# Constant products on TensorE in the waits of a fused attention and expert block

**Profile.** One profiled execution on the slowest core, in us unless ns is written; L12 is line 12 of the kernel. 1 busy time (PEld: TensorE's weight loads), 2 busy tenths in 40 slices (PEclk: granted clock), 3 DMA queues, 4 the chain that ended last, 5 costly groups with the idle time before them and its releaser, 6 DMA issues.

```text
span 475.2 us, 7382 instructions
## 1 busy us (share of the span) xinstructions
PE 366.9 (77%) x2368; PEld 133.2 (28%) x2368; DVE 299.3 (63%) x902; ACT 308.8 (65%) x389; POOL 196.6 (41%) x190
## 2 busy tenths in 40 slices
PE   3379899899899899899999999520126896888750
PEld 2213223223233233232233222100015553443330
DVE  4836758859859859859769554679986562441010
ACT  1179998999999999999998999325603342323220
POOL 5724215325324334334235102010007688888754
PEclk9969999999999999999999999855555999888895
DMA  4563303223233233133123200131002355554422
GB/s 113 152 232 83 98 1 100 61 80 89 60 88 82 57 102 80 50 108 83 46 81 87 70 25 1 46 98 59 1 0 78 106 116 104 106 96 75 87 22 22
DMA packets 41023, 36.16 MB, mean 76 GB/s; under 512 B 4460, under 2 KB 38540, under 8 KB 40724
## 3 DMA queue, kind: packets, MB, share of 16 engines
q1 hardware_dynamic: 34836, 29.20, 21.5%
q0 software_dynamic: 6144, 6.43, 8.2%
HBM read 14.33 MB, written 8.54 MB: 48 GB/s over the span
## 4 chain that ended last, share of the span: by engine, by line
PE 39%; DVE 20%; ACT 11%; POOL 11%; issue 10%; DMA 4%; SPq 2%; POOLq 1%; DVEq 0%; ACTq 0%
PE pv_ps L1446 15%; PE s_ps L1432 10%; ACT probs L469 10%; POOL out L715 7%; DVE qk_aug L1165 4%; POOL qk_aug L701 3%; PE m_ps L1456 2%; DVE k_rest L789 2%; PE m_ps L1367 2%; PE m_ps L1360 2%; PE pv_ps L1620 2%; PE m_ps L1344 2%; DVE k_part L791 2%; DMA qk_aug<-h_rows,idx_in 2%; PE s_ps L1597 1%
## 5 line engine op out<-in xcount | busy, mean ns | idle before, releaser
L469 ACT ACTIVATE probs<-s_ps 128x1024 f32<-128x1024 f32 x256 | 252.7, 1025 | 31.7 <-PE s_ps L1432 31.2
L1446 PE MATMUL pv_ps<-probs,v_aug 128*32 128x512 f32 x1024 | 137.4, 609 | 0.1
L1432 PE MATMUL s_ps<-qk_aug 64*128 64x512 bf16 x512 | 100.7, 392 | 16.7 <-ACT probs L469 8.1
L1432 PEld LDWEIGHTS s_ps<-qk_aug 64*128 64x128 bf16 x512 | 24.7, 93 | 155.5 <-ACT probs L469 119.6
L715 POOL DMA_INDIRECT out<-more,idx_out x32 | 52.9, 1654 | 14.3 <-issue 8.5
L701 POOL DMA_INDIRECT qk_aug<-h_rows,idx_in x32 | 34.6, 1081 | 56.6 <-issue 54.0
L873 DVE STREAM_TRANSPOSE pv_sb<-pv_ps 128x512 f32<-128x512 f32 x32 | 22.7, 710 | 26.0 <-PE pv_ps L1446 26.0
L586 POOL TENSOR_SCALAR ve<-mv 128x4 f32<-128x4 f32 x15 | 3.4, 230 | 71.3 <-DVE mv L759 70.3
L605 POOL CAST q_part<-qf 128x512 bf16<-128x512 f32 x7 | 7.5, 1068 | 60.0 <-DVE qf L782 60.0
L1620 PE MATMUL pv_ps<-probs,more 128*128 128x512 f32 x56 | 32.2, 724 | 0.0
L1446 PEld LDWEIGHTS pv_ps<-probs,v_aug 128*32 128x32 f32 x1024 | 20.2, 108 | 30.6 <-issue 29.3
(11 more groups left out here) (207 smaller groups left out, 552.9 us busy)
## 6 DMA issues: line engine op xcount, KB each, us to landing
qk_aug<-q_part SPq DMA_DIRECT2D x48, 128.0 KB, 2.4
qk_aug<-k_part SPq DMA_DIRECT2D x48, 128.0 KB, 2.4
h_rows<-h2e SPq DMA_DIRECT2D x8, 528.0 KB, 3.2
more<-in_w SPq DMA_DIRECT2D x16, 256.0 KB, 3.5
mod_b<-mod_rows SPq DMA_DIRECT2D x2, 1280.0 KB, 7.8
x_in_sb<-in_x SPq DMA_DIRECT2D x8, 256.0 KB, 3.2
out<-x SPq DMA_DIRECT2D x8, 256.0 KB, 2.3
qk_aug<-h_rows,idx_in POOLq DMA_INDIRECT x32, 2.8
```

What stands on the lines that cost most here:

```text
L469: nc.scalar.activation(probs[u % 4][:, 2 * half:2 * half + 2, :], s_ps[:, 2 * half:2 * half + 2, :], ACT.Exp).then_inc(s["exp_done"], 1)
L1432: ins = mm(s_ps[:, 2 * half + j, :], k_aug[b.par][rows_of, pair_of, kt * P:(kt + 1) * P], q_aug[b.par][rows_of, pair_of, :], start=True, s ...
L1446: ins = mm(pv_ps[32 * j:32 * j + VC, hg % 2, :], v_aug[b.par][:, kt, hg * HG + j, :], probs[u % 4][:, j, :], start=kt == 0, stop=kt == T - ...
```

**Old kernel.**

| what | value |
|---|---|
| median of 3 runs | 477.86 us (477.23 to 477.94) |
| the profiled execution, its own time | 477.05 us |
| its span in the profile | 475.2 us |
| mean granted TensorE clock, share of full speed | 0.897 |
| busy: TensorE, ScalarE, VectorE, GpSimd | 77%, 65%, 63%, 41% |
| chain of work that ended last: TensorE, VectorE, ScalarE, GpSimd | 39%, 20%, 11%, 11% |
| in that chain, the search's counting (VectorE, line 1165) | 4% |
| in that chain, the adds into `out` (GpSimd, line 715) | 7% |
| attention pipeline, about | 25 to 302 us |
| last batch's tail and router, about | 302 to 317 us |
| search and positions, about | 317 to 352 us |
| experts, about | 352 to 475 us |

**Computes.**

```python
mod = (silu(c) @ wmod).reshape(8, 6, 1, -1)
sa, ca, ga, sb, cb, gb = (mod[:, i] for i in range(6))
# ga and gb: magnitude held to at least 0.25, sign kept
h = layernorm(x) * (1 + ca) + sa
x = x + ga * attention(h)      # softmax over 512 keys; half of it renormalised without key 0
h = layernorm(x) * (1 + cb) + sb
x = x + gb * experts(h)

def experts(h):
    xf = h.reshape(4096, 128)
    route_prob = softmax(xf @ Ws + bs).T               # 8 x 4096
    route_vals, routes = top_k(route_prob, 512)
    xin = xf[routes]
    hid = gelu(einsum('ekd,edf->ekf', xin, W1) + b1[:, None, :])
    out = (einsum('ekf,efd->ekd', hid, W2) + b2[:, None, :]) * route_vals[..., None]
    return zeros.at[routes].add(out)
```

**Change tried.** Two helpers are added. `spare(n)` issues n products of two constant bf16 matrices, 512 columns each, into the fourth bank of the score buffer; `spare_wide` issues one float32 product of 256 columns into the same bank. Nothing reads their results, and no other engine waits for them. They are placed in TensorE's program where it waits: in the lead-in, in the last batch's tail, in and around the search, and before and between the first two experts' index products. The bank is written again by the kernel's own products before it is read.

```diff
+            def spare(n):
+
+                for _ in range(n):
+                    mm(s_ps[:, 3, :], blk[:, :], low[:, :].rearrange("p (a n) -> p a n", a=1).to_broadcast([P, T, P]),
+                       start=True, stop=True)
+
+            def spare_wide():
+                mm(s_ps[:, 3, 0:2 * D], ident, wmod_sb[:, 0:2 * D], start=True, stop=True)
...
             ins.then_inc(s["mod_t_done"], 1)
+            spare_wide()
             x_t(b0)
+            spare_wide()
             pe.wait_ge(s["w_by_half"], 2)
             q_proj(b0)
...
             mm(pv_ps[0:B, 0, :], silu[:, 0, :], wmod_sb[:, 2 * D:6 * D], start=True, stop=True).then_inc(s["mod_row_done"], 1)
+            spare(4)
             row_maxima(b0)
+            spare(4)
             scores(b0, 0, 0)
             scores(b0, 0, 1)
...
             weigh(bl, UNITS - 1)
+            spare(8)
             for i in range(2):
                 project(bl, i)
+            spare(14)
             for i in range(2):
                 pe.wait_ge(s["h2_ready"], B + i)
                 for j, t in enumerate(range(T)[half_tiles(i)]):
                     ins = nc.tensor.transpose(h2t_half[i][:, j * P:(j + 1) * P], h2e[bl.par][:, t, 0:D], ident)
                 ins.then_inc(s["h2t_done"], 1)
             route(bl)
+            spare(6)
...
             pe.wait_ge(s["limits_ready"], 3)
+            spare(5)
             with pe.Fori(0, 2 * ROUNDS) as i:
                 pe.wait_ge(s["signs_ready"], ON_ACT * i + ON_ACT)
                 mm(m_ps[:, 0, on_dve:RADIX - 1], neg_blk[:, :], sign_sum[:, :], start=True, stop=True)
                 pe.wait_ge(s["cnt_ready"], on_dve * i + on_dve)
                 mm(m_ps[:, 0, 0:on_dve], blk[:, :], cnt[:, :], start=True, stop=True).then_inc(s["tot_done"], 1)
+                spare(4)
             pe.wait_ge(s["msk"], 2)
             mm(m_ps[:, 1, 0:2], low[:, :], cnt2[:, :], start=True, stop=True)
             mm(m_ps[:, 1, 2:4], blk[:, :], cnt2[:, :], start=True, stop=True).then_inc(s["off_done"], 1)
+            spare(8)
             pe.wait_ge(s["pos_ready"], 1)
...
+            spare(12)
             pe.wait_ge(s["slot_ready"], 1)
             for e in range(2):
                 indices(e, e)
+                spare((8, 0)[e])
```

**Forecast.** The prediction took the chain of waits to run through VectorE and DMA, with TensorE mostly idle and GpSimd setting the experts' end. Savings of 0.6 + 0.9 + 1.0, about 2.5 us, gave 475.3 us, range 472.8 to 478.3.

**Effect.** Change in run time: -0.22%.

| | before | with the change |
|---|---|---|
| median of 12 runs each | 477.32 us (476.86 to 479.19) | 476.38 us (475.44 to 477.75) |
| ratio, 95% interval | | 0.9978 (0.9968 to 0.9988) |
| profiled execution: its time, its span | 477.05, 475.2 us | 476.62, 474.8 us |
| mean granted clock | 0.897 | 0.920 |
| TensorE busy | 77% | 84% |

The account below looks back on a forecast made before the run.

Parts of the forecast that it names:

- The lead-in term: Start of attention, 26 to 33 us: 1.3 us to win from a higher TensorE clock, half counted, 0.6 us.
- The tail term: Last batch's tail: faster projection, transposes and router products save 1.2 us, discounted by a quarter to 0.9 us.
- the rival that the prediction named: Clock not held: real products queue behind the 8, 14, 8 and 12 spares by 1 to 2 us each; about 482 us; slower 0.18.
- The term behind the search: Position transposes and two index products ahead of GpSimd's gathers: 1.3 us if the clock is up, discounted to 1.0 us.
- The search gave nothing, as predicted: Ten search rounds: VectorE is busy 23.90 of 25 us, so a faster TensorE gives almost nothing.
- GpSimd should carry an earlier start through: Experts: GpSimd sets their end and should pass an earlier start on to it; no separate size.

**Why the prediction was right in direction and range and too high in size.**

The prediction forecast 475.3 us, 2.5 us saved, in a range of 472.8 to 478.3. The change measured 476.38 us against 477.32, ratio 0.9978 (0.9968 to 0.9988). Faster was right, and the time lies in the range, but the range also held the time of the kernel before, and the gain was forecast more than twice too high. The main cause of the small gain, in the traces, is that TensorE's clock fell again in the first two experts, and its slow products there took back what had been won ahead of them; the two profiled executions are only 0.4 us apart.

**Main cause of the gain.** The spare products keep TensorE's clock at the higher level in the last batch's tail. With the 8 and 14 products there alone the kernel took 477.12 us against 477.83, ratio 0.9985 (0.9975 to 0.9996); the trace shows 0.36 us of it, up to the transposes of the probabilities. No run had the spare products of the search and the index products alone, so their share of the gain isn't measured in time. The projection went from 1.03 to 0.71 us and the first pair of transposes from 0.69 to 0.44. That step held, and so did the shorter position transposes (0.69 to 0.38 us) and index products (2.06 to 0.82 + 0.67 us): in the profiled execution the first gather starts 1.03 us earlier, counted from the end of attention.

**The lead-in term, 0.6 us, came to nothing.** The prediction saw that the spare products end some 3 us before the scores start and counted half of 1.3 us all the same. In the change the clock was 0.50 from 26 to 33 us, where it was 0.55 before. It rose later: the second eight weigh products took 1.86 us, before 1.19. The attention pipeline, from its first scores on, took 0.35 us longer (277.50 against 277.15), and without the lead-in's products 277.14. In four traces with these products the second eight took 1.73 to 1.94 us and the pipeline 277.33 to 277.53, in four without them 1.06 to 1.59 and 277.14 to 277.33: a cost of some 0.2 us is likely. Nor was the wait the only obstacle: with 16 products in place of four the first scores ran at the higher level, yet the clock fell between 25 and 29 us, while TensorE waited for the first exponentials (busy 2.21 of 4 us). Why the rise came later isn't settled.

**The tail term, 0.9 us, came to 0.5.** From the last weigh product to the end of the transposes of the probabilities the change saved 0.52 us. The clock fell between the 14 products and the router (0.57 from 313 to 317 us), which took 0.61 us as before; the six products behind the router then took 2.70 us and held the transposes up by about 0.4 us (operand there at 316.38 us, start at 316.85). This is the rival that the prediction named, products that queue at the lower clock, but by some tenths of a microsecond and not by 1 to 2 us in four places. With 20 products in place of 14, and four in place of six, the clock stayed at 1.00 there and this stretch was 0.55 us shorter again.

**The term behind the search, 1.0 us, came to 0.5 up to the first gather.** The position transposes gave their 0.31 us. The first index product was mis-sized: it lost 0.74 us of busy time, but its second half waits for VectorE's operand, so that its end came only 0.36 us closer to that operand's start.

**The price of a spare product doubles when the clock falls.** In the trace 14 took 3.19 us and 8 took 1.90, which is 0.215 us each, and in the search four took 1.02 or 1.87 us, 0.21 us more for each. The Trainium skill, "TensorE: Matmul & The Clock Gate", section "Wait — 56ns, not 53.3ns?", gives 215.7 ns from one 512-column product to the next at the higher clock and 426.7 ns at the lower; the trace agrees.

**The search gave nothing, as predicted.** Its clock rose from 0.50 to 0.64, and VectorE was busy 23.90 of 25 us before and after.

**"GpSimd should carry an earlier start through" is the step that failed most.** In the profiled executions, what was won up to the first gather was lost by expert 1's first add into the output: 0.76 us earlier at the first gather, 0.11 us at that add. In all eight traces the add starts 19.3 us behind the end of the fourth index product (that of expert 3), and this product has two ways to come late. Before the change it waits for VectorE, which waits for the eighth gather, and it ends 18.35 us behind the first gather. With the change the gathers are faster (the eighth 10.01 us behind the first, before 10.79), but now TensorE's own queue is last.

The clock fell to about half at 361 us, as nothing filled the waits behind the second index product; the third index product took 1.88 us (1.18 before) and the eight products behind it 3.66 us (1.99), so the fourth ended 19.01 us behind the first gather. Nine spare products more in those waits held the clock at 1.00 and it ended at 17.58 us, behind VectorE again; from first gather to that add it took 36.90 us instead of 38.32 (before the change 37.67). With the lead-in's, the tail's and this loss taken out together, the way from the first scores to that add was 2.10 us shorter than before and the ratio 0.9956 (0.9935 to 0.9978), near the 2.5 us that had been forecast for the change. That GpSimd sets the experts' end held: behind that add the chain runs through its gathers and adds, and this took 73.4 to 74.1 us in all eight traces.

**Two kinds of execution.** The loss in the first experts perhaps doesn't fall on every execution. Of 24 timed executions of the change, the 12 with a mean granted clock of 0.923 or more took 475.9 us on average (475.37 to 477.06), the 12 below it 477.1 (476.14 to 478.08). That difference is near the 1.4 us that the first experts lose in the traces, and both traces of the change are of the lower kind. That the other kind escapes just this loss is inferred: none of them was profiled. That an execution can escape it, the trace without the lead-in's products shows: its clock was 0.50 from 361 to 365 us too, but 0.73 from 365 to 370, the eight products behind the third index product took 1.99 us, and the fourth ended 17.59 us behind the first gather. But this doesn't settle why nine products more in the first experts left the median at 476.50 us, ratio 0.9977 (0.9965 to 0.9989), although the trace gained 1.3 us: all twelve executions of that kernel had a clock of 0.926 or more, yet they took 475.68 to 478.39 us. The clock alone doesn't tell the time, and the point stays open. The Trainium skill, "TensorE: Matmul & The Clock Gate", section "What's actually happening", says that one kernel has a different number of slow products from run to run; the mean clocks of 0.919 to 0.929 over these 24 executions agree with that.

**What to carry to other kernels.**

Spare products pay if the clock is still up at the next real products on the chain. With 1.08 us of waiting left behind eight of them the projection ran fast (0.71 us); with 1.88 us behind 14 the transposes did (0.44 us), but the router behind them ran slow (0.61 us, against 0.40 behind a row of 20); with 3.84 us left the first scores ran slow (1.04 us). Their price is best counted at the lower clock, twice that at the higher, since TensorE runs in order and a spare product that is late holds up the real one behind it. Follow an earlier start to the next engine's wait: here it came as far as the first gathers, and an index product behind TensorE's own slow products took it back.

**What the runs showed of the hardware.**

The granted clock of the records isn't the speed of the first products. From 9 to 14 us it reads 1.00 in the change's profile, yet the four passes of the first projection at 10.12 us take 2.04 us; in the pipeline two of these passes take 0.70 us. In the second profile of the same kernel, with the same reading of 1.00, the four take 1.10 us.

```profile
9.00:14.00 5.00, 4.31 (x11) 2.67 (x9) 3.14 (x8) 0.00 (x0) 3.23 (x4) 1.00 0.62 183
```

```profile
10.12 2.04 PE L1360 MATMUL m_ps<-h_t,wq_by 128*128 128x256 f32 x4 [0.22 <-DVE h_t L775]
...
37.75 0.70 PE L1360 MATMUL m_ps<-h_t,wq_by 128*128 128x256 f32 x2
```

With four spare products in a search round of about 2.45 us the clock went up and down again: they cost 1.02 us in some rounds and 1.87 us in others, and the mean over the search was 0.64.
